# Four row buffers for one chunk's rows, fetch queues three tiles ahead, 27 fetched fields in 16 tiles, and another order of the setup's DMAs

## What was changed

The rows of chunk 4 get a buffer of their own with four slots, as do the column indices and keys that SP loads for DVE; the other four chunks keep two slots. SP and ACT wait until the tile four back has been given up, where before they waited for the tile two back. In 16 tiles 27 fields are fetched in single rows instead of 26, and tile 0 has none; of the last 16 tiles only the last has none, where before the last three had none. The first body gets code of its own ahead of the loop. In setup SP writes the indices of the fetches out before it issues the loads of W1 and of the remaining `x`, and DVE scales tile 0's first chunks before it waits for the remaining `x`. DVE's loop holds four tiles instead of two.

```diff
-HW_SHORT = (2, 5, 8, 11, 14, 15)
+HW_SHORT = (3, 6, 9, 12, 15)
 HW_FIELDS = tuple((F - 2,) if u in HW_SHORT else (F - 3, F - 2) for u in range(16))
 BODY = len(HW_FIELDS)
-GATHERED_LAST = (13, 14, 15)
+GATHERED_FIRST = (0,)
+GATHERED_LAST = (15,)
...
+SLOTS = 4
...
-def hw_fields(u, last):
-
-    return () if last and u in GATHERED_LAST else HW_FIELDS[u]
+def hw_fields(body, u):
+
+    if isinstance(body, int) and u in (GATHERED_FIRST if body == 0 else GATHERED_LAST):
+        return ()
+    return HW_FIELDS[u]
+
+
+def hw_skipped(body, u):
+
+    skipped = u in GATHERED_FIRST
+    return len(HW_FIELDS[u]) * (int(skipped) + int(len(hw_fields(body, u)) == 0 and not (skipped and body == 0)))
...
-        rows = sb("rows", [P, 2, PAIRS - 1, 2 * EW])
+        rows = sb("rows", [P, 2, PAIRS - CP, 2 * EW])
+        last_rows = sb("last_rows", [P, SLOTS, CP - 1, 2 * EW])
...
+        def row_at(u, f):
+
+            k, col = f // 2, f % 2 * EW
+            if k < PAIRS - CP:
+                return rows[:, u % 2, k, col:col + EW]
+            return last_rows[:, u % SLOTS, k - (PAIRS - CP), col:col + EW]
+
+        def pairs_of(slot, slot4, c):
+
+            if c < CHUNKS - 1:
+                return rows[:, slot, CP * c:CP * (c + 1), :]
+            return last_rows[:, slot4, :, :]
+
+        def in_first(body, u):
+
+            return isinstance(body, int) and body == 0 and u < SLOTS
+
+        def wait_for_room(eng, body, u):
+
+
+            if not in_first(body, u):
+                eng.wait_ge(gather_ready, body * (BODY * CHUNKS) + (u - 1) * CHUNKS)
+
         def load_columns(eng, q, body, u):
 
             if q == SP_Q:
-                t, slot = body * BODY + u, u % 2
-                eng.wait_ge(col_freed, t + 1)
+                t, slot = body * BODY + u, u % SLOTS
+                if not in_first(body, u):
+                    eng.wait_ge(col_freed, t - SLOTS + 1)
+                eng.sem_inc(fetches_begun, 1)
                 eng.dma_start(col_stage[slot][0:1, :], col_index[bass.ds(t, 1), :]).then_inc(col_stage_in[slot], 16)
...
-                    eng.dma_start(rows[p:p + 1, u % 2, f // 2, col:col + EW].bitcast(U8),
+                    eng.dma_start(row_at(u, f)[p:p + 1, :].bitcast(U8),
                                   hw_bytes[f][bass.ds(first, ROW_BYTES)].unsqueeze(0)).then_inc(hw_rows_in[u], 16)
...
         def fetch_bodies(eng, name, q):
+
+            def fetch_stage(body, s, of):
+
+
+                eng.wait_ge(stage_in[q][s], body * 16 + 16)
+                eng.sem_inc(fetches_begun, 1)
+                for u in range(PER_STAGE * s, PER_STAGE * (s + 1)):
+                    wait_for_room(eng, body, u)
+                    eng.sem_inc(fetches_begun, 1)
+                    load_columns(eng, q, body, u)
+                    if hw_fields(body, u):
+                        fetch_tile(eng, name + of, q, u)
 
             for s in range(STAGES):
                 load_stage(eng, q, 0, s)
-            with eng.Fori(0, BODIES - 1) as i:
+            for s in range(STAGES):
+                fetch_stage(0, s, "_first")
+                load_stage(eng, q, 1, s)
+            with eng.Fori(0, BODIES - 2) as i:
                 for s in range(STAGES):
-
-                    eng.wait_ge(stage_in[q][s], i * 16 + 16)
-                    eng.sem_inc(fetches_begun, 1)
-                    for u in range(PER_STAGE * s, PER_STAGE * (s + 1)):
-
-                        eng.wait_ge(gather_ready, i * (BODY * CHUNKS) + (u + 1) * CHUNKS)
-                        eng.sem_inc(fetches_begun, 1)
-                        load_columns(eng, q, i, u)
-                        fetch_tile(eng, name, q, u)
-                    load_stage(eng, q, i + 1, s)
+                    fetch_stage(i + 1, s, "")
+                    load_stage(eng, q, i + 2, s)
             for s in range(STAGES):
-                eng.wait_ge(stage_in[q][s], 16 * BODIES)
-                for u in range(PER_STAGE * s, PER_STAGE * (s + 1)):
-                    load_columns(eng, q, BODIES - 1, u)
-                    if hw_fields(u, True):
-                        eng.wait_ge(gather_ready, (BODIES - 1) * (BODY * CHUNKS) + (u + 1) * CHUNKS)
-                        fetch_tile(eng, f"{name}_last", q, u)
+                fetch_stage(BODIES - 1, s, "_last")
...
             sp.dma_start(bt_col_sb[:, :], bt_col).then_inc(wt_in, 16)
-            for c in range(CHUNKS):
-                sp.dma_start(w1_sb[:, CP * c:CP * (c + 1), 0:H1], w1[:, CP * c:CP * (c + 1), :]).then_inc(w1_in[c], 16)
-            sp.dma_start(rx_sb[:, 2 * F:TILES * F], rx[:, 2 * F:TILES * F]).then_inc(rest_idx_in, 16)
-
-
             sp.wait_ge(hw_index_ready, 1)
             sp.dma_start(hw_index.rearrange("b n -> (b n)").rearrange("(p w) -> p w", p=P), hw_offset[:, :]).then_inc(hw_index_out, 16)
             sp.wait_ge(col_keys_ready, 4)
             sp.dma_start(col_index, col_first[:, :]).then_inc(col_keys_out, 16)
             sp.dma_start(col_keys, col_key[:, :, :].rearrange("t k s -> t (k s)")).then_inc(col_keys_out, 16)
+            for c in range(CHUNKS):
+                sp.dma_start(w1_sb[:, CP * c:CP * (c + 1), 0:H1], w1[:, CP * c:CP * (c + 1), :]).then_inc(w1_in[c], 16)
+                if c == 1:
+                    sp.dma_start(rx_sb[:, 2 * F:TILES * F], rx[:, 2 * F:TILES * F]).then_inc(rest_idx_in, 16)
             sp.wait_ge(hw_index_out, 16)
             sp.wait_ge(col_keys_out, 32)
...
-            def gather(u, c, last=False):
+            def gather(body, u, c):
                 slot = u % 2
                 landed = last_rows_in[u] if c == CHUNKS - 1 else rows_in[slot][c]
+                pool.wait_ge(gather_ready, body * (BODY * CHUNKS) + (u * CHUNKS + c + 1))
+                pool.sem_inc(gathers_begun, 1)
                 for f in fields_of(c):
-                    if f in hw_fields(u, last):
+                    if f in hw_fields(body, u):
                         continue
                     pool.indirect_dma_start(
-                        rows[:, slot, f // 2, f % 2 * EW:(f % 2 + 1) * EW], None, table,
+                        row_at(u, f), None, table,
                         bass.IndirectOffsetOnAxis(ap=index[:, slot, f:f + 1], axis=0),
                     ).then_inc(landed, 16)
 
-            with pool.Fori(0, BODIES - 1) as i:
+            for u in range(BODY):
+                for c in range(CHUNKS):
+                    gather(0, u, c)
+            with pool.Fori(0, BODIES - 2) as i:
                 for u in range(BODY):
                     for c in range(CHUNKS):
-
-
-                        pool.wait_ge(gather_ready, i * (BODY * CHUNKS) + (u * CHUNKS + c + 1))
-                        pool.sem_inc(gathers_begun, 1)
-                        gather(u, c)
+                        gather(i + 1, u, c)
             for u in range(BODY):
                 for c in range(CHUNKS):
-                    pool.wait_ge(gather_ready, (BODIES - 1) * (BODY * CHUNKS) + (u * CHUNKS + c + 1))
-                    gather(u, c, last=True)
+                    gather(BODIES - 1, u, c)
...
-                    last = u in GATHERED_LAST and isinstance(body, int) and body == BODIES - 1
-                    if not last:
-                        pe.wait_ge(hw_rows_in[u], (body + 1) * (16 * P * len(HW_FIELDS[u])))
-                    pe.wait_ge(last_rows_in[u], (body + 1) * (16 * (len(fields_of(c)) - len(HW_FIELDS[u])))
-                               + (16 * len(HW_FIELDS[u]) if last else 0))
+                    fetched, more = hw_fields(body, u), hw_skipped(body, u)
+                    if fetched:
+                        passes = body if u in GATHERED_FIRST else body + 1
+                        pe.wait_ge(hw_rows_in[u], passes * (16 * P * len(fetched)))
+                    pe.wait_ge(last_rows_in[u], (body + 1) * (16 * (len(fields_of(c)) - len(HW_FIELDS[u]))) + 16 * more)
                 else:
                     pe.wait_ge(rows_in[slot][c], body * (16 * CF * BODY // 2) + (u // 2 + 1) * (16 * CF))
                 bank = x_ps[(slot * CHUNKS + c) % 2]
                 for j in range(row_pairs(c)):
-                    k = CP * c + j
-                    last = nc.tensor.transpose(bank[:, j, :], rows[:, slot, k, 1:1 + 2 * E], identity)
+                    last = nc.tensor.transpose(bank[:, j, :], pairs_of(slot, u % SLOTS, c)[:, j, 1:1 + 2 * E], identity)
...
-            def tile(t, nth, slot, next_nth):
-
-                name = f"col{slot}"
-                leave(t - 1, 1 - slot, CHUNKS - 1)
...
+            def tile(name, t, nth, slot4):
+
+
+                slot, before, after = slot4 % 2, (slot4 - 1) % SLOTS, (slot4 + 1) % SLOTS
+                next_nth = nth + 1 if after == 0 else nth
+                leave(t - 1, before, CHUNKS - 1)
...
-            dve.sem_inc(col_freed, 2)
...
+            scale_x(0, 0, 0)
+            scale_x(0, 0, 1)
             dve.wait_ge(rest_idx_in, 16)
-
-
```

(116 more changed lines are left out.)

## The program it belongs to

```python
FIELD_DIMS = [26000] * 39; EMBED_DIM = 64; MLP_DIMS = [400, 400, 400]; BATCH = 16384
idx = x + OFFSETS[None, :]                                  # (16384, 39)
sv = jax.nn.sigmoid(sparse_var * 15.0); sv = jnp.where(sv > 0.001, sv, 0.0)
embed_x = emb_table[idx] * sv                               # (B, 39, 64)
trans = jnp.einsum('bfi,foi->bfo', embed_x, Wt) + bt
sum_f = trans.sum(axis=1)
fm = 0.5 * jnp.sum(sum_f * sum_f - (trans * trans).sum(axis=1), axis=-1, keepdims=True)
lin = lin_table[idx].sum(axis=1) + lin_bias
h = embed_x.reshape(B, -1)
for W, b, g, be in ((W1, b1, g1, be1), (W2, b2, g2, be2), (W3, b3, g3, be3)):
    h = jax.nn.relu((h @ W + b) * (BN_INV * g) + be)
return jax.nn.sigmoid(jnp.squeeze(lin + fm + h @ Wout + bout, axis=1))
```

## The kernel as it stood

| | |
|---|---|
| time, median of 3 runs | 5918.52 us (5917.18 to 5922.95) |
| the profiled execution | 5927.43 us, its span 5925.6 us |
| PE busy | 4074.8 us (69%) |
| DVE busy | 3222.4 us (54%) |
| POOL busy | 4420.8 us (75%) |
| POOL's indirect gathers | 4660 |
| single-row fetches | 13056 on SP's queue, 13056 on ACT's |
| DMA engines busy, mean over most of the span | 2 tenths |
| granted clock of PE, mean | 0.838 |

### Its profile

How to read it: one execution, slowest core, us unless ns; L and a number is a source line. 1 busy time by engine, 2 the same in 40 slices (tenths; PEclk the granted TensorE clock), 3 DMA queues, 4 the chain that set the end, 5 groups by cost and what they waited for, 6 DMA issues and landing times.

```text
span 5925.6 us, 123201 instructions
## 1 busy us (share of the span) xinstructions
PE 4074.8 (69%) x16396; PEld 2570.9 (43%) x16396; DVE 3222.4 (54%) x22821; ACT 1.9 (0%) x3; POOL 4420.8 (75%) x4664
## 2 busy tenths in 40 slices
PE   3766686666766666766766767667667666676668
PEld 2544454444444444444444444444444444444445
DVE  2655565555655555555555555555555555555556
ACT  0000000000000000000000000000000000000000
POOL 6777777777777777777777777777777777777775
PEclk7888898888888888888888888888888888888889
DMA  5222222222222222222222222222222222222221
GB/s 157 30 33 32 31 33 33 32 32 32 33 32 32 32 33 33 32 32 33 32 32 33 32 32 32 33 32 32 32 33 32 32 32 32 33 32 32 32 32 22
DMA packets 228132, 207.91 MB, mean 35 GB/s; under 512 B 130228, under 2 KB 152084, under 8 KB 226772
## 3 DMA queue, kind: packets, MB, share of 16 engines
q0 software_dynamic: 149120, 155.38, 14.7%
q1 hardware_dynamic: 49088, 29.58, 5.7%
q10 hardware_dynamic: 28948, 13.74, 4.4%
HBM read 197.90 MB, written 0.39 MB: 33 GB/s over the span
## 4 chain that ended last, share of the span: by engine, by line
SPq 31%; ACTq 27%; issue 14%; DMA 11%; PE 8%; DVE 6%; DVEq 2%; ACT 0%
SPq L272 24%; ACTq L272 21%; DMA rows<-hw_table 10%; SPq L267 6%; ACTq L267 6%; PE h_ps L388 4%; DVE col_rows L521 3%; PE y_ps L405 2%; DVEq L518 2%; PE x_ps L370 1%; PE q_ps L390 1%; DVE q_ps L551 1%; DVE y_ps L588 1%; DVE y_ps L590 1%; DMA col_keys<-col_key 0%
## 5 line engine op out<-in xcount | busy, mean ns | idle before, releaser
L335 POOL DMA_INDIRECT rows<-table,index x4660 | 4420.6, 949 | 1455.8 <-issue 1402.1
L388 PE MATMUL h_ps<-w_sb,xT 128*128 128x465 f32 x5120 | 2628.3, 597 | 23.1 <-DVE xT L508 23.1
L521 DVE COPY col_rows<-col_sb 128x4 uint8 x16384 | 1338.0, 197 | 444.1 <-issue 427.4
L390 PEld LDWEIGHTS q_ps<-wt_sb,xT 128*128 128x128 f32 x5120 | 1033.8, 202 | 1148.8 <-issue 1148.8
L370 PE MATMUL x_ps<-const_sb,rows 128*128 128x128 f32 x2432 | 429.8, 303 | 1475.9 <-DMA rows<-hw_table 1470.6
L508 DVE TENSOR_TENSOR xT<-x_ps,gate_sb 128x512 f32<-128x512 f32 (+1 forms) x640 | 424.7, 664 | 1687.8 <-PE x_ps L370 1685.5
L390 PE MATMUL q_ps<-wt_sb,xT 128*128 128x128 f32 x5120 | 1027.2, 284 | 7.9 <-issue 7.9
L370 PEld LDWEIGHTS x_ps<-const_sb,rows 128*128 128x128 f32 x2432 | 329.2, 156 | 1582.3 <-DMA rows<-hw_table 1247.1
L388 PEld LDWEIGHTS h_ps<-w_sb,xT 128*128 128x128 f32 x5120 | 848.8, 208 | 27.1 <-issue 22.3
L405 PE MATMUL y_ps<-w_sb,hT 100*128 100x400 f32 x2048 | 734.2, 501 | 3.0 <-DVE hT L605 2.9
L551 DVE SCALAR_TENSOR_TENSOR q_ps<-q_ps,rows 128x512 f32<-128x512 f32 (+1 forms) x640 | 441.0, 689 | 154.3 <-PE q_ps L390 146.2
(11 more groups left out here) (83 smaller groups left out, 838.9 us busy)
## 6 DMA issues: line engine op xcount, KB each, us to landing
rows<-hw_table ACTq DMA_DIRECT2D x13056, 0.3 KB
rows<-hw_table SPq DMA_DIRECT2D x13056, 0.3 KB
rows<-table,index POOLq DMA_INDIRECT x4660, 3.4
keys<-col_keys SPq DMA_DIRECT2D x128, 128.0 KB
col_sb<-col_table ACTq DMA_DIRECT2D x1, 6500.0 KB, 36.2
w_sb<-w SPq DMA_DIRECT2D x5, 928.0 KB, 39.8
rx_sb<-rx SPq DMA_DIRECT2D x1, 2457.0 KB, 42.1
col_stage<-col_index SPq DMA_DIRECT2D x128, 0.5 KB
```

Source lines behind the costliest of these rows:

```text
L335: pool.indirect_dma_start(rows[:, slot, f // 2, f % 2 * EW:(f % 2 + 1) * EW], None, table, bass.IndirectOffsetOnAxis(ap=index[:, slot, f:f ...
L388: nc.tensor.matmul(h_ps[slot][:, 0:H2], xT[:, buf, j, :], w1_sb[:, k, :], start=(k == 0), stop=(k == PAIRS - 1))
L390: last = nc.tensor.matmul(q_ps[buf][:, j, :], xT[:, buf, j, :], wt_sb[:, k, :], start=True, stop=True)
L521: last = nc.vector.tensor_copy(col_rows[:, s:s + 1].bitcast(U8), col_bytes[:, bass.ds(first - COL_BASE, WORD)])
```

## On the chip

The edit cost 2.6% of the run time.

The changed kernel took 6073.6 us (median of 4 runs, 6070.4 to 6077.6) against 5918.5 us (4 runs as well): 1.026 times the time before, 95% interval 1.024 to 1.028. It is 155 us slower, where 33.5 us less had been forecast.

A forecast was written before the change was run, and what follows sets the result against it. The prediction took POOL's gathers to bound the kernel, with room in the fetch queues. From 5918.5 us it took 11 us for gathers and 23 us for the start, giving 5885 us, between 5872 and 5907 us.

The forecast's parts named there:

- the queues' load: SP's and ACT's fetch queues: 11 x 52.3 + 5 x 27.3 = 712 us in a body, 2% under POOL's 726 us.
- a pause of 6.3 us: SP's queue before the change: it stood 6.3 us after a single-field tile's 27.3 us, taken as room in the queues.
- the premise that POOL alone bounds the kernel: POOL's 4660 gathers, 1.25 us each, follow one another nearly without a wait until 5876.4 us; the fetch queues have room.
- The rival that was named: Fetch queues: issues without a pause get 5% slower, a body takes 748 us, the kernel about 6060 us; chance of slower 0.05.
- lead of three tiles: Fetch queues: three tiles of lead even out the pairs of long tiles; no size of its own.
- The gathers taken from POOL: POOL's path: 4651 gathers instead of 4660, nine fewer at 1.25 us, 11 us saved.
- The gain at the start: Kernel's start: tile 0 gathered entirely, tile 1 fetched in its place; 20 to 25 us of the waits go.
- The tail: Kernel's end: the last tile's arithmetic after POOL's work, 49.2 us of the span, stays.

## Afterwards

### Why the prediction was wrong

**The cause.** The rows that SP and ACT fetch one by one share one limit on the DMA side, 217 to 219 ns for each row of either queue. With 27 fetched fields in 16 tiles (a body) there are 27 x 128 = 3456 rows, which take 754 us; POOL's gathers need 726 us. So the fetches, which had been level with POOL, became the bound. With 26 fields and all else of the change kept, the kernel took 5886.2 us, 0.6% less than before; with the 27th field it took 6073.6 us, 2.6% more. With ACT's rows left out, SP issued the very same rows, still for 27 fields, in 711 us a body, a row's packet ended 0.9 us after its issue instead of 13.5 us, and the kernel took 5854.7 us: the limit lies in both queues' rows together, and not in SP's issuing. When ACT had issued its last row in the changed kernel, SP's backlog ran down at 243 ns a row, near the 216 ns of both queues just before. Where this shared place lies isn't shown.

**The step that failed** is the queues' load, put at 712 us in a body and so under POOL's 726 us by 2%, from 52.3 us of issue for a tile with two fetched fields and 27.3 us for one with a single field. Issuing was taken for the work. The load measured 754 us, 5.9% more. The step leant on a pause of 6.3 us that SP made after a short tile, read as room to spare. SP stood there, but its rows did not. Before the change a row's packet already ended 9.4 us (median) after its issue, about 22 rows were under way in each queue, and the two queues' 3328 rows of a body, at 219 ns, filled its 730 us entirely. From the first row to the last (70 to 5784 us) the trace has no moment without a row under way. In the pauses the backlog shrank and never ran out; they were not free time. So the premise that POOL alone bounds the kernel, with room in the queues, failed too. The page before the change bore the mark: its chain of waits has the two queues and the DMA's landings, and no gather of POOL; in the chain by line, the landing of the fetched rows holds 10% of the span.

```profile
SPq 31%; ACTq 27%; issue 14%; DMA 11%; PE 8%; DVE 6%; DVEq 2%; ACT 0%
SPq L272 24%; ACTq L272 21%; DMA rows<-hw_table 10%; SPq L267 6%; ACTq L267 6%; PE h_ps L388 4%; DVE col_rows L521 3%; PE y_ps L405 2%; DVEq L518 2%; PE x_ps L370 1%; PE q_ps L390 1%; DVE q_ps L551 1%; DVE y_ps L588 1%; DVE y_ps L590 1%; DMA col_keys<-col_key 0%
```

The same chain in order of time, near the end of the kernel before, shows single landings (start us, us):

```profile
5687.31 16.82 DMA rows<-hw_table
...
5776.22 10.23 DMA rows<-hw_table
```

The last row of the kernel before was issued at 5776.2 us, its packet ended 7.3 us later, at 5783.5 us, and PE was released 10.2 us after the issue. With ACT's rows left out a row's packet ends 0.9 us after its issue, so most of the 7.3 us is a queue at work, not the way of one row.

The Trainium skill has a rule that fits, in "DMA: Bandwidth & Descriptors", section "Why a DMA increments its semaphore by 16 and not by 1": a DMA issued from SP or ACT runs on the largest number of DMA engines, up to 16, that divides the slowest dimension above 1 of both its access patterns; a pattern of a single element gets one engine; and the engines used are the lowest-numbered of the core. By that rule every fetched row of both queues lands on the same DMA engine. The traces agree in what they can show: the issue of a row carries it as one element of 260 bytes, each has one packet of 260 bytes (13632 issues and 13632 packets on SP's queue), the limit is shared, 217 to 219 ns a row, and it doesn't show with one queue's rows at 411 ns apart. Which engine carried a packet isn't in these traces.

**The rival that was named came true, by another mechanism.** The prediction's way to the other side was that issues without a pause get 5% slower, 748 us in a body and about 6060 us; it got a chance of 0.05. These numbers lie near the measured 754 us and 6073.6 us, but by luck. The issues did get slower, from 233 to 255 ns on SP. But they are the symptom of full queues: with the lead of three tiles taken back they cost 234 ns again, SP stood for 268 us, and the kernel still took 6070.8 us. Keeping SP and ACT in step changed nothing either (251 ns, 6078.2 us).

**The gathers taken from POOL** were counted rightly: 4651 instead of 4660 at 1.25 us, 11 us. They could not show as time, because POOL, short of indices, waited 204.5 us beyond its issues instead of 53.7 us.

**The gain at the start**, put at 20 to 25 us, was right. POOL waited 24.9 us for indices in the first 250 us before, and 0.6 us after, as tile 0 no longer waits for fetched rows. With 26 fields POOL's waits for indices in the whole run fell from 49.9 to 12.5 us, and the time by 35.5 us (5921.7 to 5886.2 us), with only one gather fewer. Which part of the change gives how much of this wasn't run.

**The tail did not stay.** Before, the span ended 48.7 us after the end of POOL's last gather (5876.9 us); after, POOL's last gather started at 5995.1 us, ended at 5996.1 us, and the span ended at 6075.8 us, 79.8 us later, since SP issued its last row only at 5999.6 us and the next to last tile had to wait for it.

**The lead of three tiles** had no effect of its own that these runs show at 27 fields (6070.8 us without it, 6073.6 us with it): a deeper buffer evens out waits, and the average rate was the limit. What the lead is worth at 26 fields wasn't run.

### What to carry to other kernels

An engine that stands between its DMA issues may still have a backlog in its queue: set the time to the landing (the DMA share of the chain, the landing pieces in order of time) beside the landing time of a lone transfer before the pause is counted as room. Here a pair of rows, one of each queue, cost its turn at a shared place (about 0.44 us) and not its issue (0.41 us a row on SP); take the rate from all queues together, here 3328 rows in a body of 730 us, and ask whether adding work leaves that rate enough. When two limits lie within 1% of each other (3328 rows at 219 ns are 729 us here, and 582 gathers at 1.25 us are 727 us), work moved from one to the other soon costs more where it goes than it saves. Here the buffers, the lead and the order of the setup together, with 26 fetched fields as before, gave 0.6%.

### What the runs showed of the hardware

- A row of 260 bytes fetched by its own DMA costs 217 to 219 ns, averaged over the gathers beside it, of a place that SP's and ACT's queues share, in the six kernels with both queues and all gathers; 210.6 ns with 22% fewer gathers. SP alone, at 411 ns between rows on average ((5675.5 - 68.3) / 13632), left 3 rows under way; one queue's backlog alone ran down at 243 ns a row after ACT's last row.
- The queues' backlog stays bounded, at a median of 31 or 32 rows in each where they never pause, and the bound shows as longer issue instructions (on SP a median of 228 ns, a mean of 255 ns and up to 715 ns in the changed kernel), not as a wait. Nothing in the list of waits names it.
- The packets of the gathers (2080 bytes) took 176 ns on average in the kernel before and 217 to 225 ns in the changed one and its variants at full gathers with both queues, the one without the lead included; with ACT's rows left out it was 202 ns. What makes them longer wasn't found. It left POOL's instructions at 948 ns.
